# Windows of 8 and 20 heads with one tile a slot, and a VectorE order without dependent neighbours

## The chip, the cores and the metric

The program runs on one core of one Trainium2 chip. The metric is the device time of one execution in microseconds: the median of three runs of the kernel before is 710.43 us (710.16 to 712.32).

## The reference

```python
# x, ctx: (16, 256, 512) float32; 32 heads of 8 channels; 512 positions
xn  = layernorm(x)                                    # over positions, no weights
kv  = einsum('bhil,bhjl->bijhl', ctx, ctx)            # products of a head's channels
y   = causal_convolution(kv, ssm_kernel[h]) + D[h] * kv
x   = x + einsum('bijhl,bhil->bjhl', y, xn)
z   = layernorm(x)                                    # rows of 512, 4096 of them
w   = softmax(z / |z| @ router_w)                     # 8 experts
top 2 of w, scaled to sum 1 -> combine
x   = x + sum_e combine[:, e] * (z @ Wa[e] @ Wb[e])   # 512 -> 128 -> 512
```

## The kernel before

A head is 128 rows (8 channels by 16 batches) of 512 positions. The loop variable `s` is a slot. Every engine walks `for s in range(END)` in its own hand-written order, and semaphores tie the five orders together.

**Convolution, slots 0 to 31.** In slot `s` TensorE convolves head `s`: `convolve(s, u)`, L778, for eight units `u`. Unit `2r + f` takes block row `r` of the 128x128 Toeplitz blocks (`toep`), with 1, 2, 3 or 4 accumulated products for r = 0 to 3, and 256 columns (f = 0) or 320 (f = 1). The units rotate through three PSUM banks (`YB`): unit n waits until VectorE has weighed unit n - 3. TensorE also turns the context of the next head (`turn_c`, L752, only for heads below `ALONE`), its normed q (`turn_q`, L763), and the finished x2 of the head before (`turn_x2`, L789), and makes the router's logits (L802).

VectorE makes the pairwise products of the next head (`products`, L1046 and L1047; `own_products`, L1016), its sums of q (`q_sums`, L1053 and L1056), weighs each unit (`weigh`, L1070 and L1073, one instruction each), and adds the weighed parts in two halves, `sum_pairs(h, i)`: four dependent instructions (L1084, L1087, L1089, L1093), each with a wait on the one before. The second reads `x_turned`, which SP loads once the previous head's pair sums are all done. From head `ALONE` = 20 on, VectorE makes the own products by itself in six dependent steps (`own_products_alone`) and TensorE no longer turns c. Every fourth slot it runs the routing chain for four heads (`first_choice`, `second_choice`: 14 dependent small steps), then `slots`, `arguments`, `shares`, and at a window's end `make_table` (12 steps) and `find_outputs` (5). ScalarE evacuates PSUM, copies tails between pair-sum steps and makes moments. GpSimd takes the inverse roots, scatters the normed rows to their experts' regions in DRAM and gathers expert outputs.

**Experts.** 28 heads go through sorted rows in two windows, `WINDOWS = [16, 12]`, which make 39 and 31 tiles of 128 rows. The window's tiles may begin in slot `opens(win) = last_head + 4`, 19 and 31, after SP has cleared eight regions (`clear_rows`) in the slot before, waited for them and loaded rows. `positions(s)` and `plan()` spread tiles over a slot, three per slot before slot 32 and four after. A tile: rows turned (L826), hidden (L844), hidden turned (L854), outputs (L863), each evacuated by ScalarE, loaded and stored by SP; rows have three buffers (`TR`), so the load of tile t + 3 waits for the turn of tile t. Here tiles 0 to 38 lie in slots 19 to 31, tiles 39 to 69 in slots 32 to 40. Gathers of heads 0 to 15 come in slots 33 to 36, of heads 16 to 27 in slots 41 to 43. After a gather VectorE combines a head with two instructions (L1293) and SP stores it.

The last four heads (28 to 31) go through all eight experts (`STEPS_ALL`): T turns rows (L873), H is a quarter of the hidden products (L888), U turns hidden (L904), O a quarter of the outputs (L915). `plan_all` puts them at two positions of a slot while tiles run and at all eight after. VectorE gates after H (`gate_hidden`, L1211) and adds after O (`add_all`, L1217).

**Start.** ScalarE's queue loads taps and the skip, VectorE adds the skip, the padded taps go to DRAM and come back as Toeplitz blocks; SP's queue loads the rest meanwhile.

Of the kernel before, what the change touches and what calls it, by code (L numbers as in the profile page):

```python
# [42 lines left out]
CHOSEN = 5  # L43
TAB, YTAB = 13, 18
# [6 lines left out]
WINDOWS = [16, 12]  # L51
# [47 lines left out]
def positions(s):  # L99

    return 8 if s >= H else 6
# [36 lines left out]

def gathers():
# [36 lines left out]
END = max(SLOTS, len(GATHER) + 1, max(s for s, p in ALL) + 1)  # L176


def ended_all(s):

    return [ALL[s, p][1] for p in range(8) if (s, p) in ALL and ALL[s, p][0] == "O" and ALL[s, p][2] == 3]
# [22 lines left out]
ALONE = opens(0) + 1  # L204
# [7 lines left out]
def batch_count(h):  # L212

    return 1 if h == 0 else 2 if h < 4 else 2 + h // 4


def build(nc, x_t, x_turned, c_t, c_flat, taps, skip, w_r, w_a, w_b, consts, out_t):
# [5 lines left out]
    with ExitStack() as ctx:  # L223
# [17 lines left out]
        skips = sb("skips", [H, 1])  # L241
# [10 lines left out]
        kp = wt[0:H].rearrange("p n c -> p (n c)")[:, 0:PAD]  # L252
# [100 lines left out]
        def _(sp):  # L353
# [70 lines left out]
            load_c_row(1)  # L424
# [3 lines left out]
            load_x(3)  # L428
            sp.wait_ge(s_padw, 16)
            load_x_turned(0)  # L430
            for h in range(4, 8):
                load_x(h)

            def weights(s):
                n = s - 3
                if 0 <= n < NB:
                    sp.dma_start(wa[:, :, n, :], w_a[:, n * P:(n + 1) * P, :].rearrange("e p n -> p e n")).then_inc(s_wa, 16)
                    part = slice(2 * n, 2 * n + 2)
# [7 lines left out]
            for s in range(END):  # L446
# [7 lines left out]
                for p, (kind, a, b) in enumerate(steps_at(s)):  # L454
# [14 lines left out]
                for w in [s - 2] if s < SLOTS else [s - 2, s - 1, s] if s == SLOTS else [s]:  # L469
                    for d in ended_all(w):  # L470
                        store_all(d)
                    for h in fetched(w - 1):
                        store(h)
# [4 lines left out]
                while ahead < min(NT, turned + TR) and opens(window_of_tile(ahead)) <= s + 1:  # L478
                    load_rows(ahead)
                    ahead += 1  # L480
            sp.wait_ge(s_out, 16 * H)

        @block.gpsimd
        def _(pool):
# [48 lines left out]
            pool.wait_ge(s_set, 2)  # L533
            scale1(0, 1, 1)
            scale1(1, 4, 2)
# [14 lines left out]
        def _(act):  # L550
# [16 lines left out]
            def moments1(h, turned):  # L567
                act.wait_ge(s_x[h % 8], 16 * (h // 8 + 1))
                if turned:
# [5 lines left out]
                nc.scalar.activation(junk[:], x[:, h, :], ACT.Copy, accum_out=total1[:, h:h + 1]).then_inc(s_mo1, 1)  # L575
# [3 lines left out]
                nc.scalar.activation(junk[:], x[:, h, :], ACT.Square, bias=nmean1[:, h:h + 1], accum_out=dev1[:, h:h + 1])\  # L579
# [110 lines left out]
            act.dma_start(kp[:, P:PAD], taps).then_inc(s_taps, 16)  # L690
            act.dma_start(skips[:], skip).then_inc(s_taps, 16)
            act.wait_ge(s_padd, 1)
            act.dma_start(padded, kp).then_inc(s_padw, 16)
            moments1(0, 0)
            act.wait_ge(s_padw, 16)
            act.dma_start(toep[:, 0, :], bass.AP(padded.tensor, 1, [[1, P], [1, L]])).then_inc(s_t[0], 16)
            norm_q(0)
            q_out(0)
            for h in range(1, 4):
                moments1(h, 1)  # L700
            norm_q(1)
            for s in range(END):
                if 1 <= s <= H:
                    copy_tails(s - 1, 1)
                evacuate(s, 0)
                evacuate_all(s, 0)
# [713 lines left out]
```

## Time and profile before

| | us |
|---|---|
| median of three runs | 710.43 |
| the profiled execution's own time | 711.64 |
| its span in the trace | 709.8 |
| TensorE busy | 640.9 (90%) |
| TensorE weight loads busy (beside it) | 481.7 (68%) |
| VectorE busy | 540.5 (76%) |
| ScalarE busy | 337.6 (48%) |
| GpSimd busy | 178.1 (25%) |

DMA moved 128 MB, 180 GB/s over the span. The mean granted TensorE clock is 0.987 of full speed. Shares of the whole span mix stretches with different limits: in the first half VectorE is busy nine tenths and more, in the last quarter it is mostly idle. So the profile is read by stretches: a timeline gives each instruction's start, length and the idle time before it; the chain of waits follows the work that ended last back to what released it.

### The profile page before, as it was taken

To read this page: it belongs to the slowest core of one execution; us is meant where nothing else is said; L and a number is where in the kernel's file an instruction comes from. 1 tells how busy PE (TensorE), PEld (TensorE's weight loads), DVE (VectorE), ACT (ScalarE), POOL (GpSimd) and SP (SyncE) were. 2 spreads that over 40 slices of the span, in tenths; PEclk is the share of its full clock that TensorE was granted. 3 is DMA by queue.
4 is the path that set the end of the run, shared out by engine and by line. 5 is a ranking of instruction groups with operands and counts; after the bars stand their busy time and mean duration, and the time that the engine had idled before them with its cause. 6 is when DMAs were issued, how large, how long until landed. Compare 5 with 4: busy or idle time off the path is not lost.

```text
span 709.8 us, 10972 instructions
## 1 busy us (share of the span) xinstructions
PE 640.9 (90%) x3260; PEld 481.7 (68%) x3260; DVE 540.5 (76%) x1078; ACT 337.6 (48%) x877; POOL 178.1 (25%) x184
## 2 busy tenths in 40 slices
PE   3988988888988898789999999999989999999994
PEld 2766766667767677567777778777767766775442
DVE  2799998999999999978888898889887433610147
ACT  4455443444534554255556566455534465564000
POOL 1000053017106303400160006000510077300660
PEclk9999999999999999899999999999999999999998
DMA  8347468226234523764465445444565389984783
GB/s 261 94 133 233 139 187 245 96 84 225 80 96 145 189 91 100 236 185 139 139 239 157 141 137 200 150 141 139 175 219 161 105 300 397 339 288 184 216 285 141
DMA packets 85736, 127.98 MB, mean 180 GB/s; under 512 B 8048, under 2 KB 40432, under 8 KB 85680
## 3 DMA queue, kind: packets, MB, share of 16 engines
q1 hardware_dynamic: 76432, 97.51, 43.2%
q0 software_dynamic: 8960, 29.37, 11.6%
q8 instruction: 28, 0.46, 0.3%
q10 hardware_dynamic: 288, 0.41, 0.3%
q14 instruction: 28, 0.23, 0.1%
HBM read 79.73 MB, written 47.53 MB: 179 GB/s over the span
## 4 chain that ended last, share of the span: by engine, by line
PE 60%; DVE 27%; DMA 6%; issue 5%; SPq 2%; ACT 1%; DVEq 0%; ACTq 0%
PE y L778 25%; PE h_ps L844 8%; PE o_ps L863 7%; DVE weighted L1087 4%; PE y L915 4%; PE y L888 4%; PE xg_ps L826 4%; DVE weighted L1084 4%; DVE pair L1046 2%; DVE qs L1053 2%; PE m_ps L802 2%; DVE weighted L1073 2%; DMA weighted<-in_x_turned_dram 2%; DVE weighted L1089 2%; DVE weighted L1070 2%
## 5 line engine op out<-in xcount | busy, mean ns | idle before, releaser
L778 PE MATMUL y<-pair,toep 128*128 128x320 f32 (+1 forms) x1280 | 345.0, 414 | 18.5 <-DVE weighted L1073 6.8
L778 PEld LDWEIGHTS y<-pair,toep 128*128 128x128 f32 x1280 | 234.1, 193 | 78.4 <-issue 15.8
L487 POOL TENSOR_TENSOR rstd<-ve,minus_half 128x2 f32<-128x2 f32 (+3 forms) x25 | 21.2, 848 | 369.1 <-DVE ve L1009 368.9
L844 PEld LDWEIGHTS h_ps<-wa,xg_turned 128*128 128x128 f32 x560 | 71.1, 193 | 35.3 <-issue 35.3
L1073 DVE TENSOR_TENSOR weighted<-y,qs 128x320 f32<-128x320 f32 x128 | 62.2, 486 | 27.4 <-PE y L778 25.3
L844 PE MATMUL h_ps<-wa,xg_turned 128*128 x560 | 77.1, 281 | 3.4 <-ACT hidden_turned L636 3.1
L512 POOL DMA_INDIRECT sorted_rows<-xn,slot_of x56 | 73.5, 1313 | 23.9 <-issue 14.9
L863 PE MATMUL o_ps<-wb,hidden_turned 128*128 x140 | 73.6, 608 | 0.8 <-ACT hidden_turned L636 0.8
L564 ACT COPY weighted<-weighted 128x288 f32<-128x288 f32 x64 | 28.3, 442 | 91.8 <-DVE weighted L1073 91.8
L1087 DVE TENSOR_TENSOR weighted<-weighted 128x768 f32<-128x768 f32 x64 | 61.3, 958 | 5.9 <-DMA weighted<-in_x_turned_dram 3.7
L1070 DVE TENSOR_TENSOR weighted<-y,qs 128x256 f32<-128x256 f32 x128 | 53.7, 419 | 12.2 <-PE y L778 11.4
L1084 DVE TENSOR_TENSOR weighted<-weighted 128x768 f32<-128x768 f32 x64 | 60.8, 950 | 0.8 <-ACT weighted L565 0.8
L558 ACT COPY qs<-t_ps 128x512 f32<-128x512 f32 x32 | 18.8, 586 | 89.5 <-PE t_ps L763 89.5
L1053 DVE TENSOR_TENSOR qs<-qs 128x1536 f32<-128x1536 f32 x32 | 56.1, 1752 | 2.7 <-ACT qs L559 2.7
L1046 DVE TENSOR_TENSOR pair<-c_in 128x1536 f32<-128x1536 f32 x32 | 56.0, 1749 | 0.1
L624 ACT COPY xg_turned<-xg_ps 128x512 f32<-128x512 f32 x70 | 41.1, 587 | 31.4 <-PE xg_ps L826 30.9
L642 ACT COPY yo<-o_ps 128x512 f32<-128x512 f32 x70 | 40.9, 584 | 29.1 <-PE o_ps L863 28.9
L826 PE MATMUL xg_ps<-cst,xg 128*128 128x128 f32 x280 | 42.5, 275 | 4.3 <-DMA xg<-sorted_rows 4.3
L763 PE MATMUL t_ps<-cst,qn 128*128 128x128 f32 x128 | 20.2, 282 | 26.4 <-DVE pair L1016 22.0
L826 PEld LDWEIGHTS xg_ps<-cst,xg 128*128 128x128 f32 x280 | 33.9, 142 | 12.9 <-DMA xg<-sorted_rows 4.9
L763 PEld LDWEIGHTS t_ps<-cst,qn 128*128 128x128 f32 x128 | 14.8, 143 | 38.0 <-issue 30.6
L1217 DVE TENSOR_TENSOR x<-y,x 128x512 f32<-128x512 f32 x4 | 2.8, 692 | 40.2 <-PE y L915 40.2
(131 smaller groups left out, 876.5 us busy)
## 6 DMA issues: line engine op xcount, KB each, us to landing
xg<-sorted_rows SPq DMA_DIRECT2D x70, 256.0 KB, 3.6
outputs<-yo SPq DMA_DIRECT2D x70, 256.0 KB, 2.7
c_in<-in_c_t_dram SPq DMA_DIRECT2D x32, 352.0 KB, 4.9
x<-in_x_t_dram SPq DMA_DIRECT2D x32, 256.0 KB, 5.4
weighted<-in_x_turned_dram SPq DMA_DIRECT2D x32, 256.0 KB, 3.3
out_dram<-x SPq DMA_DIRECT2D x32, 256.0 KB, 2.9
toep<-padded_taps SPq DMA_DIRECT2D x31, 256.0 KB, 4.3
sorted_rows<-zeros SPq DMA_DIRECT2D x23, 256.0 KB, 3.9
```

The lines of the kernel that those rows point to most:

```text
L512: nc.gpsimd.indirect_dma_start(sorted_x, bass.IndirectOffsetOnAxis(slot_of[:, k, h:h + 1], 0), xn[:, h % XR, :], None).then_inc(s_sc[h % X ...
L624: nc.scalar.copy(xgt[:], xg_ps[:]).then_inc(s_xe, 1)
L778: product = pe.matmul(y_ps[no % YB][:, 0:hi - lo], toep[:, h % 2, (r - n) * P:(r - n + 1) * P], pair[:, h % 2, n, lo:hi], start=(n == 0), ...
L826: turned = pe.matmul(xg_ps[:, n * P:(n + 1) * P], xg[:, t % TR, n * P:(n + 1) * P], ident, start=(n == 0), stop=(n == NB - 1), is_transpos ...
L844: product = pe.matmul(h_ps[:, 0:RANK], xgt[:, n * P:(n + 1) * P], wa_flat[:, bass.ds(offsets[t] + n * RANK, RANK)], start=(n == 0), stop=( ...
L863: pe.matmul(o_ps[:], hidt[:, t % 2, :], wb_flat[:, bass.ds(offsets[t], L)], start=True, stop=True).then_inc(s_o, 1)
L1046: nc.vector.tensor_tensor(p[:, :, 0:D0].rearrange("p n (d c) -> p n d c", d=3), repeated(own), shifted(own, B), ALU.mult)
L1053: nc.vector.tensor_tensor(q[:, :, 0:D0].rearrange("p n (d c) -> p n d c", d=3), repeated(own), shifted(own, B), ALU.add)\
L1070: nc.vector.tensor_tensor(strips[:, r, 0:2, TAIL:STRIP], y[:, 0:2 * CH].rearrange("p (d c) -> p d c", d=2), q[:, 0:2 * CH].rearrange("p (d ...
L1073: nc.vector.tensor_tensor(wt[:, r, 2 * STRIP + TAIL:W4 + CH // 2], y[:, 0:REC - 2 * CH], q[:, 2 * CH:REC], ALU.mult)\
L1084: nc.vector.tensor_tensor(rolled, own, rolled, ALU.add).then_inc(s_sum, 1)
L1087: nc.vector.tensor_tensor(rest, rest, rolled, ALU.add).then_inc(s_sum, 1)
```

## The change

- `WINDOWS` becomes `[8, 20]` (23 and 47 tiles); they open in slots 11 and 31. `positions` gives two positions, that is one tile, to a slot before 31, four (two tiles) to every fourth, six to slot 31 and eight after. From the functions: tiles 0 to 22 lie in slots 11 to 29 (the last output in 30), 23 to 25 in slot 31, 26 to 69 in slots 32 to 43.
- `ALONE` becomes 32: all heads' own products use the turned context, and `own_products_alone` is never run.
- Gathers of heads 0 to 7 come in slots 33 and 34. Heads 8 to 27 are gathered in one go after the last tile (slot 44) and combined in groups of 2, 6, 6, 6 after the gating of heads 28 to 31 (`last_added`).
- The dense steps of heads 28 to 31 start in slot 43 and run at all positions from 44 to 48.
- VectorE's order within a slot is rewritten with 21 places: every chain is cut into single steps (`sum_pairs(h, i, k)`, `choose(q, k)`, `slots`, `lengths`, `arguments`, `shares`, `make_table`, `find_outputs`), with another instruction between two steps of one chain; each step waits for the one before.
- `ranks(q)` on TensorE moves behind unit 4 of its slot, followed by unit 5. From slot 11 on ScalarE evacuates a tile's rows before it copies the tails.
- Start: taps and skip are one transfer, first on SP's queue; the padded write and the first Toeplitz load are on SP's queue; GpSimd runs one power ahead; first moments no longer wait for the transpose of q; VectorE weighs two units before centring the router. Weights are loaded over eight slots instead of four.

```diff
-WINDOWS = [16, 12]
+WINDOWS = [8, 20]
 def positions(s):
-    return 8 if s >= H else 6
+    return 8 if s >= H else 6 if s >= opens(NW - 1) else 4 if s % QUAD == 1 else 2
 def gathers():
-    while j < DENSE:
+    while j < LAST:                       # LAST = FIRST[-1] = 8
         some = []
-        while j < DENSE and len(some) < (1 if s <= H else 4) and done_slot(window_of_head(j)) < s:
+        while j < LAST and len(some) < 4 and s > H and done_slot(window_of_head(j)) < s:
...
-    return table
+    return table + [[]] * (SLOTS - len(table)) + [list(range(LAST, DENSE))]
 def plan_all():
-            if left and (s >= SLOTS or p % 4 == 1):
+            if left and (s >= SLOTS or p % 2 == 0 and PLAN[s][p][1] is None):
+def last_added(d):
+    i = d - DENSE
+    return list(range(min(DENSE, LAST + max(0, 6 * i - 4)), min(DENSE, LAST + 6 * i + 2)))
-ALONE = opens(0) + 1
+ALONE = opens(NW - 1) + 1
 # SP, start
+            sp.dma_start(taps_mem[:, P:PAD + 1], taps).then_inc(s_taps, 16)
             load_x(0)
...
             load_c(0)
+            sp.wait_ge(s_padd, 1)
+            sp.dma_start(padded, kp).then_inc(s_padw, 16)
             load_x(1)
+            sp.wait_ge(s_padw, 16)
+            load_toeplitz(0)
+            load_c_row(1)
             load_c(1)
 # TensorE, in a slot
                 if this:
                     convolve(s, 4)
+                routed = s % QUAD == 1 and 0 <= (s - 5) // QUAD < NSQ
+                if routed:
+                    ranks((s - 5) // QUAD)
+                    convolve(s, 5)
 # VectorE, pair sums: one step a call
+            def sum_pairs(h, i, k):
+                done = SUMS * (2 * h + i) + k
+                if k == 0:
+                    dve.wait_ge(s_wt, NU * h + NU // 2 * (i + 1))
+                    dve.wait_ge(s_tail, 2 * (2 * h + i) + 1)
+                    nc.vector.tensor_tensor(rolled, own, rolled, ALU.add).then_inc(s_sum, 1)
...
+                elif k == 2:
+                    dve.wait_ge(s_sum, done)
+                    nc.vector.tensor_tensor(w[:, :, W0:W4], w[:, :, W0:W4], w[:, :, W4:WX], ALU.add).then_inc(s_sum, 1)
```

VectorE's slot after the change (`small(s, n)`, the small steps due at place n, stands between any two of them, n = 0 to 20; the guards on `s` are left out here):

```python
weigh(s, 0);            weigh(s, 1);            sum_pairs(s - 1, 1, 0); own_products(s + 1)
sum_pairs(s - 1, 1, 1); weigh(s, 2);            sum_pairs(s - 1, 1, 2); weigh(s, 3)
sum_pairs(s - 1, 1, 3); near_products(s + 1);   weigh(s, 4);            far_products(s + 1)
near_q_sums(s + 1);     sum_pairs(s, 0, 0);     far_q_sums(s + 1);      sum_pairs(s, 0, 1)
weigh(s, 5);            sum_pairs(s, 0, 2);     weigh(s, 6);            sum_pairs(s, 0, 3)
weigh(s, 7)
```

`small` puts `choose(q, 0..8)` at places 12 to 20 of slot 4q + 4 and the rest at places 0 to 4 of the next; `slots` at 10 and 11 and `arguments` at 13 and 14 there; `shares` at 12 to 14 of slot 4q + 6; a window's table at places 13 to 20 of its last routed slot and 0 to 3 of the next, `find_outputs` at 4 to 8.

## Rows read from the trace of the kernel before

**Rows 1.** TensorE's timeline, slots 1, 11, 12: start us, us, what, idle before.
```profile
37.59 0.63 PE L763 MATMUL t_ps<-cst,qn 128*128 128x128 f32 x4 [1.22 <-DVE pair L1016]
...
187.15 0.63 PE L763 MATMUL t_ps<-cst,qn 128*128 128x128 f32 x4 [1.22 <-DVE pair L1016]
...
197.03 1.05 PE L752 MATMUL t_ps<-cst,c_row 128*128 128x128 f32 x8
197.92 2.10 PE L778 MATMUL y<-pair,toep 128*128 128x256 f32 x8
```

**Rows 2.** VectorE's timeline, slots 11 and 12; columns as in rows 1.
```profile
193.56 0.96 DVE L1087 TENSOR_TENSOR weighted<-weighted 128x768 f32<-128x768 f32 x1
194.55 0.42 DVE L1089 TENSOR_TENSOR weighted<-weighted 128x256 f32<-128x256 f32 x1
195.01 0.42 DVE L1093 TENSOR_TENSOR x_turned<-weighted 128x256 f32<-128x256 f32 x1
195.35 0.48 DVE L1073 TENSOR_TENSOR weighted<-y,qs 128x320 f32<-128x320 f32 x1
...
209.60 0.19 DVE L1133 TENSOR_TENSOR lg<-m_ps,red 128x32 f32<-128x32 f32 x1
209.82 0.19 DVE L1134 SCALAR_TENSOR_TENSOR lg<-lg,cst 128x32 f32<-128x32 f32 x1
```

**Rows 3.** The chain of waits, slots 20 to 22: start us, us, what.
```profile
336.14 0.96 PE o_ps L863 x2
...
356.71 0.96 PE o_ps L863 x2
...
375.08 0.96 PE o_ps L863 x2
```

**Rows 4.** The chain of waits, one tile's parts in slot 31.
```profile
541.35 0.44 PE xg_ps L826 x4
541.79 0.11 PE h_ps L854
...
542.44 0.86 PE o_ps L863 x2
543.30 0.89 PE h_ps L844 x8
```

**Rows 5.** The chain of waits, from the last unit to the tail's heads.
```profile
556.70 2.17 PE y L778 x8
...
576.50 5.87 DMA xg<-sorted_rows
...
655.34 6.87 PE y L888 x16
...
670.52 6.87 PE y L888 x16
```

**Rows 6.** The chain of waits, start.
```profile
9.21 6.07 DMA toep<-padded_taps
```

**Rows 7.** TensorE's timeline, first tile and a wait in the tail.
```profile
309.35 0.80 PE L826 MATMUL xg_ps<-cst,xg 128*128 128x128 f32 x4 [2.86 <-DMA xg<-sorted_rows]
...
582.42 0.66 PE L826 MATMUL xg_ps<-cst,xg 128*128 128x128 f32 x4 [1.42 <-DMA xg<-sorted_rows]
```

**Rows 8.** VectorE's timeline, last pair sum of head 17.
```profile
296.14 0.43 DVE L1093 TENSOR_TENSOR x_turned<-weighted 128x256 f32<-128x256 f32 x1
```

**Rows 9.** Windows: stretch, us, busy by engine, granted clock, DMA share, GB/s.
```profile
306.00:325.00 19.00, 16.14 (x89) 13.14 (x88) 14.30 (x30) 10.55 (x27) 1.59 (x3) 0.91 0.49 144
...
590.00:610.00 20.00, 20.00 (x106) 13.14 (x105) 6.35 (x9) 9.89 (x25) 15.28 (x16) 1.00 1.03 391
```

**Rows 10.** GpSimd's timeline, first and last gather issue of the last group.
```profile
660.15 0.94 POOL L528 DMA_INDIRECT qs<-outputs,out_of  x1 [49.04 <-DMA outputs<-yo]
...
689.29 0.95 POOL L528 DMA_INDIRECT qs<-outputs,out_of  x1 [0.30 <-issue]
```

**Rows 11.** VectorE's timeline, the last combines.
```profile
704.41 2.98 DVE L1293 SCALAR_TENSOR_TENSOR x<-qs,share,x 128x512 f32<-128x512 f32 x4
```

More of the change, by code:

```diff
@@ L175 @@
 ALL = plan_all()
-END = max(SLOTS, len(GATHER) + 1, max(s for s, p in ALL) + 1)
+END = max(SLOTS, max(s for s, p in ALL)) + 1
+def last_added(d):
+    i = d - DENSE
+    return list(range(min(DENSE, LAST + max(0, 6 * i - 4)), min(DENSE, LAST + 6 * i + 2)))
 def ended_all(s):
-    return [ALL[s, p][1] for p in range(8) if (s, p) in ALL and ALL[s, p][0] == "O" and ALL[s, p][2] == 3]
+    order = []
+    for p in range(8):
+        kind, d, i = ALL.get((s, p), (None, 0, 0))
+        if kind == "H" and i == 3:
+            order += [(False, h) for h in last_added(d)]
+        elif kind == "O" and i == 3:
+            order.append((True, d))
+    return order
 EARLY = sum(len(some) for some in GATHER[:H + 1])
@@ L480, in _ @@
                     ahead += 1
+            for h in last_added(H):
+                store(h)
             sp.wait_ge(s_out, 16 * H)
@@ L974, in _ @@
                 through_all(s, 1)
-                if s % QUAD == 1 and 0 <= (s - 5) // QUAD < NSQ:
-                    ranks((s - 5) // QUAD)
                 if this:
@@ L990, in _ @@
                 through_all(s, 3)
-                if this:
+                if this and not routed:
                     convolve(s, 5)
@@ L1163, in slots @@
+                ins.then_inc(s_rt, 1)
+            def slots(q, k):
                 hs = slice(QUAD * q, QUAD * q + QUAD)
@@ L1223, in all_experts @@
                         gate_hidden(d, i // 2)
+                        if i == 3:
+                            for h in last_added(d):
+                                combine(h)
                     elif kind == "O" and i == 3:
@@ L1312, in _ @@
             for s in range(END):
-                this, following, quad = s < H, s + 1 < H, (s - 5) // QUAD
-                routed = s % QUAD == 1 and 0 <= quad < NQ
-                if this:
+                this, following, back = s < H, s + 1 < H, 1 <= s <= H
+                if 0 < s < H:
                     weigh(s, 0)
+                small(s, 0)
+                if 0 < s < H:
                     weigh(s, 1)
-                if 1 <= s <= H:
-                    sum_pairs(s - 1, 1)
+                small(s, 1)
@@ L1320, in _ @@
+                if back:
+                    sum_pairs(s - 1, 1, 0)
+                small(s, 2)
                 if s + 1 < ALONE:
                     own_products(s + 1)
-                if s % 2 and 0 <= (s - 3) // 2 < H // 2:
-                    lengths((s - 3) // 2)
+                small(s, 3)
+                if back:
+                    sum_pairs(s - 1, 1, 1)
+                small(s, 4)
                 if this:
                     weigh(s, 2)
-                    weigh(s, 3)
-                ended = window_of_head(QUAD * quad) if routed and quad < NSQ and QUAD * quad + QUAD - 1 == last_head(window_of_head(QUAD * quad)) else None
@@ L1328, in _ @@
-                choosing = s % QUAD == 0 and 0 <= (s - 4) // QUAD < NQ
-                if routed and quad < NSQ:
-                    slots(quad)
-                if ended is not None:
-                    keep_ends(ended)
+                small(s, 5)
+                if back:
+                    sum_pairs(s - 1, 1, 2)
+                small(s, 6)
+                if this:
+                    weigh(s, 3)
+                small(s, 7)
+                if back:
+                    sum_pairs(s - 1, 1, 3)
@@ L1341, in _ @@
+                small(s, 12)
+                if this:
+                    sum_pairs(s, 0, 0)
+                small(s, 13)
+                if following:
+                    far_q_sums(s + 1)
+                small(s, 14)
+                if this:
+                    sum_pairs(s, 0, 1)
+                small(s, 15)
                 if this:
                     weigh(s, 5)
-                if choosing:
-                    first_choice((s - 4) // QUAD)
-                if ended is not None:
-                    make_table(ended)
@@ L1347, in _ @@
-                if s % QUAD == 2 and 0 <= (s - 6) // QUAD < NQ:
-                    shares((s - 6) // QUAD)
+                small(s, 16)
+                if this:
+                    sum_pairs(s, 0, 2)
+                small(s, 17)
+                if this:
+                    weigh(s, 6)
+                small(s, 18)
+                if this:
+                    sum_pairs(s, 0, 3)
+                small(s, 19)
+                if this:
+                    weigh(s, 7)
+                small(s, 20)
```

471 lines of the change are left out of this document (267 added, 204 removed).

## The prediction

> **What bounds the kernel now.** I read the page first (VectorE busy 76%, TensorE 90% of the span), then the timelines of both engines slot by slot, then the chain of waits. A slot is one head's turn of the convolution loop. Three stretches have different limits.
>
> In slots 1 to 18 no expert tile runs. From the transpose of q in slot 1 to that in slot 11 ten slots take 187.15 - 37.59 = 149.6 us [rows 1], 14.96 each. VectorE hardly idles there, while TensorE stands 1.22 us ahead of each transpose, waiting for VectorE's own products. So VectorE is the bound. The reader is to see in its rows [rows 2] how an instruction is followed. L1093 lasts 0.42 us and an independent one starts after 0.34. L1089 has the same size, but its follower needs its result and starts after 0.46; L1087 (0.96 long) lets its dependent follower start after 0.99, where 0.08 less than its own length would be 0.88. A dependent neighbour so costs 0.11 to 0.12 us. In the routing chain steps of 0.19 follow at 0.22, where about 0.11 would do.
>
> In slots 19 to 31 three tiles run in each, and the chain is TensorE without a gap: 18.37 us from slot to slot, 20.57 in a routed one [rows 3]. One tile's parts there are 0.44 + 0.11 + 0.86 + 0.89 = 2.30 us [rows 4]. So a head's convolution, turn of q, turn of x2 and logits are 18.37 - 6.90 = 11.47 us, and with the turn of c (0.89, the step from 197.03 to 197.92 [rows 1]), which slots before ALONE have, 12.36. TensorE idles 2.6 us per slot of the first kind.
>
> After slot 31 the tail runs from 558.87 (2.17 after 556.70) to the last tile's output at 655.34, 96.5 us, then 54.5 us of heads 29 to 31, gathers, adds and stores [rows 5].
>
> **The change, part by part**, against the profiled execution's span of 709.8 us (its time is 711.64, 1.8 more, and 1.2 above the median of 710.43).
>
> *Start, -2.5 us.* The taps go first on SP's queue with the skip in one transfer; the first Toeplitz load, 6.07 us [rows 6], no longer shares the queues with six other loads issued ahead of it. I expect 4 to 4.5, and VectorE weighs the first two units without waiting for three heads' deviations. Against it, padded taps now queue behind four loads. Bounds +1 and -5. The turn of c 1 waits for a load issued later; TensorE's own work covers it.
>
> *Slots 1 to 10, 149.6 to 134.5 us.* Seven dependent pairs per slot (three in each pair sum, one in the q sums) get something between them: 7 x 0.12 = 0.84 us. The own products, now behind the first pair-sum step, release the transpose of q earlier, so TensorE stays ahead and VectorE's small waits at a slot's end (about 0.2 before each of the first two weighings) go: 0.4. Ten slots: 12.4. Two quads of routing, 21 small steps each at 0.11 less, and the lengths: 5.5. The first window's table now falls in here, 17 steps spread over two slots: +2.5. 149.6 - 12.4 - 5.5 + 2.5 = 134.2, and 0.3 for a late transfer. The ends are TensorE's floor, 10 x 12.36 plus two groups of ranks = 126, and no gain, 152. I take the sum: it is nearest to rows that show the spacing. A transfer loses cover: x turned may be loaded once the previous head's last pair sum is done, which now comes about 1.3 us later in the slot; 5.2 us remain to its use instead of 6.8. That cover gone would cost its lateness only.
>
> *Slots 11 to 30, one tile each, two in a routed one.* VectorE needs about 13.1, TensorE 12.36 + 2.30, so TensorE decides. I walked one such slot: unit 5 is weighed about 7.2 us after unit 3's convolution, and the bank is wanted after 8.5; rank steps stand behind unit 4 and their input is ready. TensorE should not wait. 20 x 12.36 = 247.2; 23 tiles 52.9; five groups of ranks at 1.1 (half of what a routed slot has more than its neighbour, 2.20 [rows 3]; bounds 0 and 2.2) 5.5; 1.5 for ends: 307.1 us. Note that slots 20 to 31 now turn c on TensorE instead of computing on VectorE: 12 x 0.89 = 10.7 us more TensorE work, which is inside this sum.
>
> *Openings, +12 us.* The first tile waited 2.86 us at 309.35 [rows 7]. From the last pair sum, finished at 296.56 (0.42 after 296.14 [rows 8]), to 309.35 are 12.8 us: SP waits there, issues the x load and the zero rows, waits for them, loads the rows. After the change that sum ends about 4.9 us into slot 10, whose length is about 13: the first tile is late by 4.9 + 12.8 - 13.4 = 4.3. In slot 30 it ends 6.5 us in and the slot is 14.7: late by about 4.3 again. After each, the clock: from 306 to 325 us the granted clock was 0.91 [rows 9], that is part of the stretch at 1.2 instead of 2.4 GHz after that idle time, 19 x 0.09 = 1.7 us of work. 2 x 6.0 = 12. Bounds 4 and 20.
>
> *Slot 31:* 11.47 - 0.44 (no next q) + 6.90 = 17.9 us.
>
> The stretch from slot 1's transpose of q to the last unit was 558.87 - 37.59 = 521.3. It becomes 134.5 + 307.1 + 12 + 17.9 less the 5.2 of slot 1 that precede the mark = 466.3: **-55.0 us**.
>
> *Tail up to the last tile's output, +17 us.* 44 tiles instead of 31: 13 x 2.30 = 29.9. Head 28's dense work, before woven between tiles, now stands behind them save 2.2 us: 15.18 us a head (655.34 to 670.52 [rows 5]) - 2.2 = 13.0 less. Sixteen gathered heads in here become eight, but with pure tiles at 2.3 us each the loads and stores ask 0.52 MB / 2.3 us = 225 GB/s; with a gathered head of 1 MB in and out per 2.5 us the sum is above the 391 GB/s that the busiest window shows [rows 9]. The old kernel lost 1.42 us at such a place, 582.42 [rows 7]. I leave that loss as it is for half the heads at twice the squeeze; bounds -2 and +10.
>
> *End, +10 us.* Behind the last tile TensorE has 13.5 us of head 28 and 3 x 15.18: 59.0, then add 0.7 and a store 2.4. Beside it GpSimd issues 40 gathers for 20 heads. It began 4.8 us after the last output and took 1.25 each (660.15 to 690.24, 24 of them [rows 10]): 4.8 + 50.2 = 55, landing about 4.5 (the row load at 576.50 took 5.87 [rows 5], the last store 2.4), the last head's combine 1.5, add 0.7, store 2.4 (707.4 [rows 11] to 709.8): 64.5 in all, against 54.5. GpSimd's pace ends it, by 2 us. The four heads' combines behind the last dense add (5.8 us) go.
>
> Sum: -2.5 - 55.0 + 17 + 10 = **-30.5 us**: span 679.3, and 710.4 - 30.5 = **680 us**.
>
> **A rule against it.** The rows show that an independent follower starts before its predecessor's recorded end and a dependent one after it [rows 2]. The Trainium skill, VectorE: DVE Perf Modes, The DRAIN you can't avoid, says that each instruction waits for the pipe to empty whatever is chained, so that only the count of instructions matters. By that rule the order would give back nothing of the 0.84 us. These rows speak against it.
>
> **Rivals.**
> (a) *The order gives nothing.* Spacing follows the data paths, not dependence, and slots 1 to 10 stay at 14.96 with the table on top, 152: +17; single-tile slots, VectorE about 14.5 against 15.2, lose a few tenths: 697 to 702. For it: instructions of different kinds stand in the compared rows. Against: the 0.34 and 0.46 are of the same size. 5%. This is the result that the page's rule would give.
> (b) *Lock-step.* With three banks and 4.4 us of VectorE work between units 4 and 5, TensorE waits for a bank or a result about 0.8 us in every single-tile slot: 20 x 0.8 = +16, 696. For: the engines are within 2 us of each other. Against: my walk has 1.3 us to spare, and three-tile slots show no gap. 14%.
> (c) *Openings hidden.* Zero rows and tables, started two slots earlier in VectorE's order, are in time: -10, 670. Against: SP's wait for x turned. 12%.
> (d) *The tail starves.* Tiles go at the transfers' pace: three buffers of rows, and where a load plus its issue takes 8.5 us instead of 5, a tile takes 2.9 instead of 2.3: 44 x 0.6 = 26, and the end (16.8 MB in 64 us) stretches by 12: +38, 718, slower. It decides once a load takes longer than three tiles, 6.9 us. For: 391 GB/s is reached, one load of 5.87 us stalled TensorE [rows 5, 7]. Against: beside eight heads' gathers only tile traffic remains, 225 GB/s. 6%.
> (e) *The edit is inert*, where slots stay bound elsewhere and the 13 tiles' shift cancels it: within 0.3%. 2%.
>
> **How the numbers follow.** The forecast of 680 (672 to 688) has 61%, (a) 5, (b) 14, (c) 12, (d) 6, (e) 2. Range 667 to 698: it holds forecast, (b), (c) and part of (a), about 85%, less for terms missed together. 0.3%, 2 us, is what a measurement tells here. Faster 0.92, same 0.02, slower 0.06.
>
> **What would show it.** Right: slots 2 to 9 about 13.2 us apart, VectorE without gaps; L1084 to L1093 with something between and 0.08 less than their length to the next start; slots 12 to 30 at 14.7, routed 18, without TensorE waits; a wait of some 4 us at the first tile of both windows; about 2.35 us per tile after slot 31; the end set by gathers, 64 us behind the last tile. Wrong: TensorE waits for weighings in single-tile slots, or for row loads in the tail.

## The result, and the profile after

The changed kernel takes 690.3 us, median of 4 runs (686.2 to 691.3), against 710.3 for the kernel before beside it: a ratio of 0.971, 95% interval 0.966 to 0.976. Its profiled execution has a span of 689.5 us, where the forecast's steps gave 679.3. The forecast of 680 is 10 us too low: the time lies within the stated range of 667 to 698, but outside the 672 to 688 to which the forecast itself gave 61%. From here line numbers are those of the kernel after: TensorE convolution L813, turn of c L787, of q L798, of x2 L824, tiles L861 to L898, dense work L908 to L950; VectorE pair sums L1129, L1134, L1137, L1142 in this order, own products L1053, weighings L1114 and L1117, combines L1363; GpSimd gathers L560; SP zero rows L407, row loads L424.

The page after: the share of TensorE rose from 90 to 94% and that of VectorE fell from 76 to 70%; the 4 and the 6 inside TensorE's row are the two openings.

```profile
span 689.5 us, 11138 instructions
PE 648.2 (94%) x3356; PEld 495.2 (72%) x3356; DVE 484.5 (70%) x1019; ACT 340.0 (49%) x877; POOL 192.2 (28%) x188
PE   4999999994999999999999999999699999999996
```

TensorE's timeline after (start us, us, what, idle before), the lines that answer to [rows 1, 7]:

```profile
32.81 0.60 PE L798 MATMUL t_ps<-cst,qn 128*128 128x128 f32 x4
...
113.12 0.60 PE L798 MATMUL t_ps<-cst,qn 128*128 128x128 f32 x4
...
153.94 0.63 PE L798 MATMUL t_ps<-cst,qn 128*128 128x128 f32 x4 [0.64 <-DVE pair L1053]
...
156.74 0.66 PE L824 MATMUL t_ps<-cst,x_turned 128*128 128x128 f32 x4 [0.88 <-DVE x_turned L1142]
...
165.22 0.67 PE L813 MATMUL y<-pair,toep 128*128 128x256 f32 x2 [1.44 <-DVE weighted L1117]
172.83 1.11 PE L861 MATMUL xg_ps<-cst,xg 128*128 128x128 f32 x4 [6.94 <-DMA xg<-sorted_rows]
...
475.50 0.66 PE L824 MATMUL t_ps<-cst,x_turned 128*128 128x128 f32 x4 [1.16 <-DVE x_turned L1142]
...
489.73 1.11 PE L861 MATMUL xg_ps<-cst,xg 128*128 128x128 f32 x4 [6.67 <-DMA xg<-sorted_rows]
```

The wait of 1.22 us for own products ahead of nearly every turn of q is gone. In its place stand two waits of nearly 7 us for the first tile of each window, and slot 10 is slow by itself (0.64, 0.88 and 1.44 us).

VectorE's timeline in slot 7, the answer to [rows 2]:

```profile
111.03 0.95 DVE L1129 TENSOR_TENSOR weighted<-weighted 128x768 f32<-128x768 f32 x1
111.90 0.69 DVE L1053 TENSOR_TENSOR pair<-t_ps,c_in 128x512 f32<-128x512 f32 x1
112.50 0.95 DVE L1134 TENSOR_TENSOR weighted<-weighted 128x768 f32<-128x768 f32 x1
113.36 0.42 DVE L1114 TENSOR_TENSOR weighted<-y,qs 128x256 f32<-128x256 f32 x1
...
113.76 0.42 DVE L1137 TENSOR_TENSOR weighted<-weighted 128x256 f32<-128x256 f32 x1
```

Each step gives way 0.07 to 0.09 us before its recorded end: 0.87 for 0.95, 0.34 for 0.42.

Stretches of the slots with tiles (length, then each engine's busy time, the granted clock, DMA share and GB/s): the first opening, two single-tile slots, a routed one.

```profile
165.20:178.40 13.20, 6.24 (x25) 5.47 (x26) 4.59 (x10) 1.83 (x4) 0.89 (x2) 0.61 0.68 209
226.70:241.37 14.67, 14.67 (x81) 11.95 (x80) 13.20 (x27) 9.15 (x23) 1.57 (x4) 1.00 0.61 210
...
256.03:270.70 14.67, 14.67 (x81) 11.96 (x80) 14.21 (x38) 9.25 (x23) 0.90 (x2) 1.00 0.44 132
270.70:288.77 18.07, 18.07 (x105) 14.88 (x104) 13.60 (x28) 9.21 (x26) 12.11 (x11) 1.00 0.54 203
```

TensorE is busy all through the three later slots. In the opening the granted clock is 0.61 on average, and 0.50 from the first tile on, 172.83 to 178.21: that work ran at 1.2 GHz.

The chain of waits through the first opening (start us, us, what):

```profile
156.35 0.34 DVE x_turned L1142
156.71 0.61 SPq L400
...
157.51 1.19 SPq L407
...
158.88 1.98 SPq L407
...
160.91 1.38 SPq L390
...
164.66 4.80 DMA sorted_rows<-zeros
...
170.24 2.55 DMA xg<-sorted_rows
...
172.83 1.11 PE xg_ps L861 x4
```

The last pair sum of slot 10 (L1142) frees SP's load of x turned; behind it stand zero rows, the load of c, more zero rows, their landing, and the row load: 16.15 us from the sum's end at 156.68 to the first tile. Yet the sum held SP for 0.4 us only, behind 2.9 us of waiting for the table. SP's waits in this opening (what waited for what: us in total, times, longest), and then its wait for the sum in the opening of the kernel before:

```profile
SPq L365 <- DVE table L1333: 2.9, 1, 2.9
SPq L400 <- DVE x_turned L1142: 0.4, 1, 0.4
```

```profile
SPq L379 <- DVE x_turned L1093: 3.3, 1, 3.3
```

In the second opening SP doesn't wait for the pair sum at all. The chain there starts when SP reads the table, whose last step (L1333) ended at 472.24, and the first tile comes 16.1 us behind that read:

```profile
473.60 0.69 SPq L365
...
481.74 3.41 DMA sorted_rows<-zeros
...
487.07 2.61 DMA xg<-sorted_rows
```

The end. GpSimd's timeline (the second, a middle and the last of 40 gathers), and then VectorE's, the answers to [rows 10, 11]:

```profile
627.40 0.94 POOL L560 DMA_INDIRECT qs<-outputs,out_of  x1 [0.30 <-issue]
...
648.51 1.15 POOL L560 DMA_INDIRECT qs<-outputs,out_of  x1 [0.30 <-issue]
...
678.60 1.15 POOL L560 DMA_INDIRECT qs<-outputs,out_of  x1 [0.30 <-issue]
```

```profile
681.08 1.53 DVE L1363 SCALAR_TENSOR_TENSOR x<-qs,share,x 128x512 f32<-128x512 f32 x2
684.43 1.54 DVE L1363 SCALAR_TENSOR_TENSOR x<-qs,share,x 128x512 f32<-128x512 f32 x2 [1.82 <-DMA qs<-outputs,out_of]
685.89 0.68 DVE L1277 TENSOR_TENSOR x<-y,x 128x512 f32<-128x512 f32 x1
```

A gather's issue took 0.94 us at first, and 1.15 us while VectorE's combines ran, with 0.30 between two; the last combine waited for the last gather.

### The profile page after: what moved, and what is told of

It reads as the page before. It is cut to its first block, busy times and chain, and to the rows that moved or that the text cites. A ratio compares the mean times of both kernels' runs of the same rounds, so it can differ in the third digit from the quotient of the medians.

```text
span 689.5 us, 11138 instructions
## 1 busy us (share of the span) xinstructions
PE 648.2 (94%) x3356; PEld 495.2 (72%) x3356; DVE 484.5 (70%) x1019; ACT 340.0 (49%) x877; POOL 192.2 (28%) x188
## 4 chain that ended last, share of the span: by engine, by line
PE 68%; DVE 8%; DMA 7%; POOL 6%; issue 5%; SPq 4%; ACT 0%; POOLq 0%; DVEq 0%; ACTq 0%
PE y L813 35%; PE h_ps L879 9%; PE o_ps L898 8%; PE xg_ps L861 4%; PE t_ps L787 4%; PE m_ps L837 3%; DMA xg<-sorted_rows 3%; POOL qs L560 2%; POOL pair L560 2%; DVE weighted L1134 2%; PE t_ps L824 2%; SPq L407 1%; PE t_ps L798 1%; DMA weighted<-in_x_turned_dram 1%; POOL got L560 1%
## 5 line engine op out<-in xcount | busy, mean ns | idle before, releaser
L813 PE MATMUL y<-pair,toep 128*128 128x320 f32 (+1 forms) x1280 | 341.4, 414 | 4.6 <-DVE weighted L1117 4.1
L813 PEld LDWEIGHTS y<-pair,toep 128*128 128x128 f32 x1280 | 236.0, 193 | 63.2 <-issue 8.6
L519 POOL TENSOR_TENSOR rstd<-ve,minus_half 128x2 f32<-128x2 f32 (+2 forms) x26 | 24.0, 924 | 271.6 <-DVE ve L1046 271.5
L1117 DVE TENSOR_TENSOR weighted<-y,qs 128x320 f32<-128x320 f32 x128 | 62.7, 490 | 41.4 <-PE y L813 41.1
L544 POOL DMA_INDIRECT sorted_rows<-xn,slot_of x56 | 79.6, 1422 | 30.2 <-DVE slot_of L1227 15.3
L879 PE MATMUL h_ps<-wa,xg_turned 128*128 x560 | 78.5, 284 | 0.3 <-ACT xg_turned L662 0.2
L898 PE MATMUL o_ps<-wb,hidden_turned 128*128 x140 | 72.2, 597 | 0.0
L1271 DVE TENSOR_TENSOR weighted<-y,gate 128x512 f32<-128x512 f32 x8 | 5.5, 690 | 93.8 <-PE y L923 93.8
L1114 DVE TENSOR_TENSOR weighted<-y,qs 128x256 f32<-128x256 f32 x128 | 54.0, 422 | 18.0 <-PE y L813 18.0
L1134 DVE TENSOR_TENSOR weighted<-weighted 128x768 f32<-128x768 f32 x64 | 61.0, 953 | 6.1 <-issue 3.2
L1129 DVE TENSOR_TENSOR weighted<-weighted 128x768 f32<-128x768 f32 x64 | 61.2, 956 | 1.7 <-ACT weighted L600 1.1
L861 PE MATMUL xg_ps<-cst,xg 128*128 128x128 f32 x280 | 43.2, 278 | 15.4 <-DMA xg<-sorted_rows 15.4
L861 PEld LDWEIGHTS xg_ps<-cst,xg 128*128 128x128 f32 x280 | 34.0, 144 | 19.0 <-DMA xg<-sorted_rows 16.6
L560 POOL DMA_INDIRECT qs<-outputs,out_of x20 | 20.7, 1034 | 91.8 <-DMA outputs<-yo 86.0
L787 PEld LDWEIGHTS t_ps<-cst,c_row 128*128 128x128 f32 x256 | 36.0, 205 | 11.1 <-issue 6.5
L787 PE MATMUL t_ps<-cst,c_row 128*128 128x128 f32 x256 | 36.6, 290 | 6.1 <-DMA c_row<-in_c_flat_dram 6.1
```

What stands on the lines that cost most here:

```text
L544: nc.gpsimd.indirect_dma_start(sorted_x, bass.IndirectOffsetOnAxis(slot_of[:, k, h:h + 1], 0), xn[:, h % XR, :], None).then_inc(s_sc[h % X ...
L560: nc.gpsimd.indirect_dma_start(fetched_to[i][:, k, :], None, outputs_of[win], bass.IndirectOffsetOnAxis(out_of[:, k, h:h + 1], 0)).then_in ...
L787: turned = pe.matmul(t_ps[:, n * P:(n + 1) * P], c_row[:, n * P:(n + 1) * P], less_sum, start=(n == 0), stop=(n == NB - 1), skip_group_che ...
L813: product = pe.matmul(y_ps[no % YB][:, 0:hi - lo], toep[:, h % 2, (r - n) * P:(r - n + 1) * P], pair[:, h % 2, n, lo:hi], start=(n == 0), ...
L861: turned = pe.matmul(xg_ps[:, n * P:(n + 1) * P], xg[:, t % TR, n * P:(n + 1) * P], ident, start=(n == 0), stop=(n == NB - 1), is_transpos ...
L879: product = pe.matmul(h_ps[:, 0:RANK], xgt[:, n * P:(n + 1) * P], wa_flat[:, bass.ds(offsets[t] + n * RANK, RANK)], start=(n == 0), stop=( ...
```

## The experiments

Ratios are to the kernel before, run on the same chip beside each; brackets are 95% intervals.

**1. The old groups with the new order.**

```diff
-WINDOWS = [8, 20]
+WINDOWS = [16, 12]
-    return 8 if s >= H else 6 if s >= opens(NW - 1) else 4 if s % QUAD == 1 else 2
+    return 8 if s >= H else 6
```

> The changed kernel with the old windows of 16 and 12 heads and three tiles a slot from slot 19; its VectorE order, start, context turned on TensorE and end stay. Theory (TensorE is never short of work once tiles run; windows only decide how many slots are bound by VectorE): TensorE's work is that of the changed kernel, eight more slots run at VectorE's 13.1 instead of being filled, +6 to +8; the openings stay; about 696 (690 to 702). Rival (the windows carry the gain, the order only little): 705 to 712, as before.

Measured: 685.8 us, ratio 0.965 [0.960, 0.970], faster than the full change, and 10 us below what was expected. One opening remains, with 6.28 us:

```profile
263.60 0.63 PE L798 MATMUL t_ps<-cst,qn 128*128 128x128 f32 x4 [1.20 <-DVE pair L1053]
266.68 0.66 PE L824 MATMUL t_ps<-cst,x_turned 128*128 128x128 f32 x4 [1.15 <-DVE x_turned L1142]
280.51 1.11 PE L861 MATMUL xg_ps<-cst,xg 128*128 128x128 f32 x4 [6.28 <-DMA xg<-sorted_rows]
```

Against this span of 684.2, the full change is 4.9 us dearer up to the last unit (it ends there 25.0 us earlier, but has done 13 tiles fewer, 29.9 us of TensorE), 2.8 cheaper in the tail and 3.2 dearer at the end, where 40 gathers stand instead of 24: together the 5.3 us between the spans. In the 4.9 stands a second late opening, some 10.7 us, against some 6 that tiles in eight more slots bring. So the regrouping by itself costs about 5 us (4.5 between the medians; the two intervals overlap, so the rows carry this), and the rest of the change, its order, start, tail and end together, brings more than the whole gain.

**2. The new groups with the old order.**

```diff
-WINDOWS = [16, 12]
+WINDOWS = [8, 20]
-ALONE = opens(0) + 1
+ALONE = opens(NW - 1) + 1
-    return 8 if s >= H else 6
+    return 8 if s >= H else 6 if s >= opens(NW - 1) else 4 if s % QUAD == 1 else 2
```

SP's loop also walks eight positions in every slot here, so that its loads and zero rows keep their places in slots with few tiles.

> The kernel before with windows of 8 and 20 heads and one tile a slot, and the context turned on TensorE for all heads; VectorE's old order, old start, old end. Theory: slots 1 to 10 stay at 14.96 (+13 over the changed kernel), single-tile slots are bound by VectorE's dependent chains and its late own products at 15 to 16 instead of 14.67 (+10 to +20), start +2 to +4: 712 to 728, no faster than before. Rival (windows carry the gain): 690 to 700.

Measured: 746.8 us, 1.049 [1.045, 1.053], far slower than expected. Single-tile slots take 14.66 us here too, but a routed one 20.08 instead of 18.07. The old arrangement of the tail weaves dense work of heads 28 and 29 between the tiles, so the tail up to the last tile's output, at 672.2, takes 133.2 us instead of 114.1, and 72 us still follow: the last 12 of the 40 gathers wait for buffers that VectorE's combines free only behind the last dense add, at 714.34. Of the 54.9 us over the changed kernel's span 30.5 lie before the last unit, 19.1 in the tail and 5.3 at the end. The regrouping needs the rest of the change, the new tail and end as much as VectorE's slot order; the parts don't add.

**3. The new kernel with its pair sums side by side.** The rest of the change stays: the grouping, the start, c turned on TensorE, the places of ranks and routing steps, the tail and the end.

```diff
                 if back:
-                    sum_pairs(s - 1, 1, 0)
+                    for k in range(SUMS):
+                        sum_pairs(s - 1, 1, k)
...
                 if this:
-                    sum_pairs(s, 0, 0)
+                    for k in range(SUMS):
+                        sum_pairs(s, 0, k)
```

The other three steps of each half are taken out of their places.

> The changed kernel, only the four pair-sum steps of each half stand side by side again (at the place of the first). Theory: 6 dependent pairs a slot at 0.11 to 0.12 us cost 0.7 us in slots that VectorE bounds, ten of them, +6 to +8, and nothing in single-tile slots, where TensorE decides at 14.67: 695 to 699. Rival 1 (spacing does not follow dependence): 690. Rival 2 (the long block delays units and TensorE waits in tile slots as well): 705 and more.

Measured: 711.5 us, 1.000 [0.997, 1.002]: the whole gain is gone. This is well above the 695 to 699 expected, at the number of rival 2. Slots 1 to 10 take 12.8 us longer. The slots with tiles lose a little each, which the theory had put at nothing: three single-tile slots and a routed one take 63.0 us against 62.07, some 4.5 us over the twenty, and that is all that shows of rival 2's waits there. The profiled execution, 707.7 us, is among the fastest of ten (707.5 to 712.9), so the rows show only 16.4 of the 21 us between the medians. VectorE's timeline in slot 7, and TensorE's in slot 6:

```profile
117.62 0.95 DVE L1129 TENSOR_TENSOR weighted<-weighted 128x768 f32<-128x768 f32 x1
118.70 0.96 DVE L1134 TENSOR_TENSOR weighted<-weighted 128x768 f32<-128x768 f32 x1
119.69 0.42 DVE L1137 TENSOR_TENSOR weighted<-weighted 128x256 f32<-128x256 f32 x1
```

```profile
106.80 0.63 PE L798 MATMUL t_ps<-cst,qn 128*128 128x128 f32 x4 [1.33 <-DVE pair L1053]
```

A dependent step starts after 1.08 (for 0.95) and 0.99 (for 0.96), where the follower of such a step started after 0.87 and 0.86. ScalarE's copies of the tails, which L1134 also waits for, had always ended over 1 us before L1129 did, so it isn't that. From slot 1 to slot 10, start to start less duration averages +0.12, +0.03 and +0.07 us behind L1129, L1134 and L1137, and -0.09 in the kernel after: 0.50 a half, 18 halves, 9.0 us of the 12.4 between these marks; the rest lies behind other instructions, weighings and routing steps among them, and isn't traced singly. The TensorE wait of 1.33 us is back with it. I took that wait for a second cost of its own, and the next run tests that.

**4. The same, own products ahead of the block.**

```diff
+                if s + 1 < ALONE:
+                    own_products(s + 1)
                 if back:
                     for k in range(SUMS):
                         sum_pairs(s - 1, 1, k)
-                if s + 1 < ALONE:
-                    own_products(s + 1)
```

> As the kernel with adjacent pair-sum steps, but VectorE's own products stand ahead of the block of the other half instead of behind it. Theory: the adjacent steps cost by two separate ways, six dependent pairs per head at 0.12 us = 7 us in slots 1 to 10, and own products that come late, so that TensorE reaches VectorE late, 5 to 6 us. Here only the first is left: slots 1 to 10 take 143 us, the kernel about 706. Rival 1: the dependent pairs alone make it all, slots 1 to 10 stay at 149. Rival 2: it is all the late own products, slots 1 to 10 come back to 137 and the kernel to 692.

Measured: 719.3 us, 1.012 [1.010, 1.014]. The wait ahead of the turn of q is gone and the kernel is 8 us slower (nine slots take 137.8 us instead of 133.5), so my theory of two separate costs fell. Rival 1, that the dependent pairs make it all, is nearest, though neither rival had this way of making it worse. Waits in slots 1 to 10: TensorE's in this kernel, VectorE's in this kernel, VectorE's in the kernel of experiment 3 (what waited for what: us in total, times, longest):

```profile
PE y L813 <- DVE weighted L1117: 14.0, 9, 2.1
```

```profile
DVE pair L1053 <- PE t_ps L787: 2.7, 6, 0.5
DVE pair L1053 <- issue: 2.3, 2, 1.2
```

```profile
DVE weighted L1134 <- DMA weighted<-in_x_turned_dram: 2.1, 2, 1.5
DVE weighted L1117 <- PE y L813: 0.4, 2, 0.3
```

In experiment 3 VectorE hardly waited: it was the bound, and TensorE's 1.33 us was only where the slack of the faster engine showed. Moved ahead, the own products stand before c is turned, VectorE itself now waits, and TensorE's slack shows at a weighing instead, 14.0 us in nine waits. What the new order gives is spacing, and a place for the own products between two steps of a sum, where in most slots neither engine waits for the other.

**5. Tiles a slot later.** Regions are cleared where they were, and the first tile comes a slot after.

```diff
-    return last_head(win) + 4
+    return last_head(win) + 5
-ALONE = opens(NW - 1) + 1
+ALONE = H
-                        if s == opens(win) - 1 and p < E // 2:
+                        if s == opens(win) - 2 and p < E // 2:
```

ScalarE's order keeps its slots (`opens(0) - 1` for `opens(0)` in two places).

> The changed kernel, regions cleared in the same slots as now, but each window's first tile one slot later (12 and 32). Theory (the openings cost 6.9 + 6.7 us of waiting and some 4 us at the lower clock because zero rows are cleared behind the wait for the previous head's pair sums; TensorE's other work is the same): the waits at both first tiles vanish, -12 to -18, about 675 (671 to 680). Rival (slot 11 and the tail only take over what is saved): 686 to 690.

Measured: 676.8 us, 0.950 [0.945, 0.954]. Both long waits are gone, with the clock's loss behind them. The first tile at 179.22 follows without a wait:

```profile
179.22 0.60 PE L861 MATMUL xg_ps<-cst,xg 128*128 128x128 f32 x4
```

So starting a slot later gives back 13.5 us between the medians, 14.6 between the spans. The two openings had cost some 19 us in waits and clock; part of it comes back in the tail, which with three more tiles is 8.9 us longer where their work is 5.1. This beats both kernels.

**6 and 7. The groups, with later tiles.** Number 6 is number 5 with `WINDOWS = [12, 16]` and two tiles a slot from slot 16 on, number 7 with the old `[16, 12]` and three.

```diff
-WINDOWS = [8, 20]
+WINDOWS = [12, 16]
-    return 8 if s >= H else 6 if s >= opens(NW - 1) else 4 if s % QUAD == 1 else 2
+    return 8 if s >= H else 4 if s >= opens(0) else 2
```

> Groups of 12 and 16 heads instead of 8 and 20, on top of the tiles that start a slot later; two tiles a slot from slot 16 on. Theory (each stretch has its own bound): slots of two tiles take 12.36 + 4.6 = 17.0 us, so TensorE's work before the last unit is what it was, four slots (12 to 15) are VectorE's at about 13 instead of TensorE's 14.7 with a tile, and 8 more tiles are done by slot 31, 18 us out of the tail. The end has 32 gathers instead of 40, 8 x 1.34 = 10.7 us less for GpSimd, so the end is TensorE's 59 us and an add and a store: 63 us instead of 66. Forecast 673 to 676, against 676.8 for 8 and 20. Rival: two tiles a slot leave VectorE too little cover between units 4 and 5 or the two loads a slot come late; then TensorE waits about 0.8 us in 16 slots and it takes 685 or more.

> The old groups of 16 and 12 heads, with the new order and tiles that start a slot later. Theory: against the same groups without the later start (685.8) the wait of 6.28 us at the first tile, the 1.15 us ahead of it at the transpose of x2 and some 1 to 2 us of lower clock go, one more slot is VectorE's (+0.5): 677 to 678. The groups then hardly matter once no opening is late. Rival: what the groups cost is the rate in the slots without tiles; slots 11 to 19 are then VectorE's, 9 of them, and the time is 682 or more.

Measured: 677.3 us, 0.951 [0.948, 0.955], and 679.5, 0.957 [0.953, 0.960], where 677 to 678 was expected. Slots with one, two and three tiles take 14.66, 16.96 and 19.26 us, a tile 2.30 each. With 12 and 16, 8 more tiles are through by the last unit, which ends 20.8 us later (506.3 for 485.6), 2.4 more than 8 x 2.30; the tail is 15.3 shorter instead of 18.4; and the end, now TensorE's, is 3.1 shorter, as expected: VectorE's last dense add waits 4.72 us for TensorE and for no gather. The first two take back what the third gives; the forecast of 673 to 676 had counted neither. Once no opening is late, the groupings differ by 0 to 3 us, about what one kernel's own runs spread.

**8. Tiny combines.** Each add covers 8 of 512 columns, so most expert outputs are not added.

```diff
-... (x[:, h, :], fetched_to[i][:, k, :], share[:, k, h:h + 1], x[:, h, :], ALU.mult, ALU.add)
+... (x[:, h, 0:8], fetched_to[i][:, k, 0:8], share[:, k, h:h + 1], x[:, h, 0:8], ALU.mult, ALU.add)
```

> The kernel after with 8 of 512 columns in each add of the 28 gathered heads (so most of their expert outputs are not added); the gathers, the waits and the order are unchanged. Theory: a gather's issue on GpSimd takes 0.94 us alone and 1.15 while VectorE runs its 512-column adds with two inputs in SBUF; here nearly all take 0.94, a gather comes each 1.13 us instead of 1.34, GpSimd is done 8 us earlier and TensorE sets the end: 2 to 3 us less in all. Rival: the longer issue comes from the gathers' own traffic or from the wait for a free buffer; it stays at 1.15 and the end where it was.

Measured: 688.1 us, a single run, span 686.2. The second and the last gather, and VectorE's last lines:

```profile
628.33 0.95 POOL L560 DMA_INDIRECT qs<-outputs,out_of  x1 [0.30 <-issue]
...
675.85 0.95 POOL L560 DMA_INDIRECT qs<-outputs,out_of  x1 [0.30 <-issue]
```

```profile
681.21 0.49 DVE L1363 SCALAR_TENSOR_TENSOR x<-qs,share,x 128x8 f32<-128x8 f32 x2 [3.64 <-DMA qs<-outputs,out_of]
682.74 0.69 DVE L1277 TENSOR_TENSOR x<-y,x 128x512 f32<-128x512 f32 x1 [1.04 <-PE y L950]
```

Nearly every gather takes 0.94 or 0.95 and comes 1.25 us after the one before (the expectation's 1.13 left out the 0.30 between two). The last add now waits for TensorE and starts 3.15 us earlier. The single time, 688.1, lies within the changed kernel's own runs; what decides are the rows. So the longer issue comes from VectorE's long adds. Those adds read both inputs in SBUF. VectorE's gatings (L1271), as wide but with one input in PSUM, don't lengthen a gather: in the changed kernel one at 627.96, inside the gather of 627.40, left it at 0.94. The Trainium skill, GPSIMD Engine Reference, 1. Specifications, says that the two engines share their SBUF interfaces and contend when a VectorE instruction has two SBUF inputs. The trace agrees, with 0.20 us more on a gather.

**9 and 10. Where c is turned.** Both on number 5 (676.8). Number 9 computes the own products on VectorE alone from head 20 on, as the kernel before did; number 10 only those of heads 14, 18, 22, 26 and 30, in routed slots.

```diff
-ALONE = H
+ALONE = 20
```

```diff
-ALONE = H
+ALONE = [h for h in range(opens(0) + 1, H) if (h - 1) % QUAD == 1]
+TURNED = [h for h in range(H) if h not in ALONE]
-                if s + 1 < ALONE:
+                if s + 1 in TURNED:
...
```

> On the kernel whose tiles start a slot later (676.8): from head 20 on the own products are computed on VectorE alone, as in the kernel before, so TensorE turns no c in slots 19 to 31. The question is what the 12 turns of c, 0.89 us each, cost in single-tile slots. Theory (the longer engine sets the slot): TensorE's part of a single-tile slot falls from 14.66 to 13.77, and VectorE's rises from about 12.9 by 1.85 (six steps of 0.41 + 0.30 + 0.22 + 0.22 + 0.69 + 0.69 for one of 0.68) and some of the chain's dependent followers to about 14.8; 9 such slots lose 0.1 to 0.4 each, 3 routed ones, where VectorE stands idle over 4 us, win 0.89: 675 to 679. Rival: the two engines slip past each other and VectorE's longer part is hidden; the sum of TensorE's work counts, 12 x 0.89 = 10.7 less: 666 to 668.

> The same own products on VectorE alone, but only those of heads 14, 18, 22, 26 and 30, which are computed in the routed slots 13, 17, 21, 25 and 29 with two tiles, and again on the kernel with 676.8. Theory: in those slots VectorE stands idle over 4 us and TensorE never, so 5 x 0.89 = 4.4 us go: a routed slot takes 17.2 us instead of 18.07 and the kernel 672 to 673. Rival: the six steps stand between the weighings of units 3 to 6, a bank comes free later and TensorE waits; routed slots stay at 18 or longer, 676 or more.

Measured: number 9 682.6 us, 0.963 [0.960, 0.966]. Routed slots fall to 17.19, by 0.89 as expected, but plain ones rise to 15.4 to 15.9, with a TensorE wait of 1.4 to 1.9 for the last of the six steps (12.9 us in eight waits). Neither sum held: the added work costs VectorE's length and a late product besides. Turning c on TensorE in the single-tile slots, as the change does, is right by 6 us.

Number 10: 674.6 us, 0.949 [0.946, 0.952], the lowest median, though the ratio is that of number 5 (0.950) within either interval. In the rows the routed slots' turn goes without a new wait; four of the five heads bring 0.89 each, and head 14's only 0.2, as VectorE sets that slot. Of the 4.4 us expected 2.2 come between the medians. Another 1.35 went to the clock: behind a wait of 1.29 us at the turn of x2 in slot 30, TensorE took 8.31 us for the work that took 6.96 in number 5, behind a wait of 1.04. Number 10, then number 5:

```profile
464.85:473.16 8.31, 8.31 (x28) 6.14 (x29) 7.24 (x17) 1.42 (x5) 0.27 (x1) 0.80 0.96 280
```

```profile
467.25:474.21 6.96, 6.96 (x29) 5.02 (x29) 6.96 (x17) 1.18 (x5) 0.00 (x0) 1.00 1.00 301
```

## Why the forecast held, and where it missed

The forecast had 679.3 for the span by its steps, the trace has 689.5. Going through them:

- *Start*: -2.5 forecast. The first Toeplitz load kept TensorE waiting 0.28 us only, landing at 11.3 instead of after 15.3 [rows 6]; the mark of slot 1's turn of q came 4.8 us earlier, 2.3 better than forecast.
- *Slots 1 to 10*: 134.5 forecast, 136.2 measured (29.0 to 165.2). The order was given 0.84 + 0.4 us a slot; taking six of its seven pairs back costs 1.38 (12.4 / 9), 1.00 of it behind the sums' steps, so a pair is 0.12 to 0.21, not 0.12. Three loads of x turned came 1.5 to 1.6 us late (slots 2, 6 and 10), the loss of cover that was named; 0.3 was allowed for it.
- *Slots with one tile*: 14.7 and 18 forecast, 14.67 and 18.07 measured, no TensorE wait. This was the part with the largest rival, lock-step, and the windows rule it out: 14.67 busy of 14.67.
- *Openings*: 12 forecast, about 19 measured over the forecast's other terms: 9.8 (6.94 and 2.86 at the lower clock), 8.0 in slot 31, and 1.2 at the turn of x2 in slot 30. **This is the step that was mis-sized, by 7 us.** In the first opening the sum ended 7.4 us into slot 10 instead of 4.9, and SP's chain from there took 16.15 instead of 12.8. Slot 10's start to the tile's place was 16.6, not 13.4, and 7.4 + 16.15 - 16.6 = 6.95, the wait in the row. SP's chain was longer as zero rows, x turned and c now go out in the same few us: two issues took 1.19 and 1.98, the landing 4.80. I had carried over the old chain's length as if the change moved nothing on SP's queue.
- *What released SP there*: the forecast took the pair sum, as in the kernel before, where SP waited 3.3 us for it. After the change SP waits 2.9 us for the table and only 0.4 for the sum in the first opening, and in the second for the table alone. A sum in time would have saved 0.4 us of the first wait and nothing of the second. The table's steps, spread over two slots, set both openings, and the forecast had counted them only as 2.5 us of VectorE's time.
- *The clock behind the second opening*: TensorE took 6.75 us from 489.73 to 496.48, at a granted clock of 0.56, for work that the rows of later slots show in 3.8, so 2.9 us went there, where 1.7 was forecast. That slot 31 shows only 1.3 above its forecast of 17.9 besides the wait is because the outputs of two of its three tiles, 0.86 each, fall behind the last unit.
- *The last unit's end*: 501.4 forecast, 508.5 measured. The openings' 7 make it; the better start and the longer slots 1 to 10, with a shorter part of slot 1 ahead of the mark, about cancel.
- *Tail*: 113.5 forecast, 114.1 measured, waits of 0.2 to 1.6 us. Rival (d) had its premise once, a row load of 6.95 us, and its result nowhere.
- *End*: 64.5 forecast (its terms add up to 64.1), 66.9 measured. Named rightly as GpSimd's; its pace was 1.34 us instead of 1.25, the contention of experiment 8, 3.6 us over 40 gathers.

Rival (a), the order gives nothing, is refuted twice: by the rows of VectorE after, and by experiment 3, where only adjacency came back, with the same instructions and as many of them, and ten slots took 12.8 us longer. The Trainium skill, VectorE: DVE Perf Modes, The DRAIN you can't avoid, says that the next instruction doesn't start until the pipe is empty, whether or not a semaphore stands between. The measurement differs, an independent follower starting 0.09 us before the recorded end and a dependent one 0.03 to 0.13 behind it, and the measurement decides. Rival (b), lock-step, had the nearer number with 696, but its mechanism is in no row: single-tile slots show no wait. Rival (c), openings hidden, became true only where the tiles came a slot later (experiment 5). What no step of the forecast asked is what the regrouping is worth beside the rest: it was summed into the slots, the tail and the end, and experiment 1 shows that it costs about 5 us of a gain which the rest of the change makes. How that gain divides between order, start, tail and end was tested for the order alone (experiment 3); the start is read from the rows only.

## What to carry to other kernels

Where VectorE is the bound, put something independent between each two steps of which one needs the other; and before a TensorE wait is booked as a gain, see whether VectorE waits too in that stretch, as the faster engine's slack shows somewhere whatever the order. When work is moved earlier, walk the whole chain behind it anew, queue by queue, and ask at each step which of its waits now ends last, above all at the places where a stage opens. Two such places cost two thirds of what the change brought, and starting the consumer one slot later gave it back.

## What the hardware showed beyond that

- A dependent VectorE follower starts 0.03 to 0.13 us after its predecessor's recorded end, an independent one 0.09 before it; the largest cost, 0.21 in all, is behind L1129. Why it is 0.12 behind L1134, of the same size, is open.
- A gather's issue on GpSimd took 0.94 us alone or beside a VectorE gating with one input in PSUM, and 1.15 us beside VectorE adds with both inputs in SBUF.
- After a wait of 1.29 us in slot 30 of number 10, 6.96 us of TensorE work took 8.31 at a granted clock of 0.80, so a short wait was once followed by a loss of its own length. After 1.04 us in number 5, and after 1.46 us in slot 6 of the changed kernel, the clock stayed at 1.00, so the length of the one wait does not tell it.
- An issue on SP took 0.3 to 0.7 us as a rule, and single ones 1.19 to 1.98 us in the crowded first opening.
